# A two-layer language-model tower: who adds gathered expert rows, splits pieces and copies values between the attentions

### Which function is being tuned?

```python
h = h + L0_attn(layernorm(h))
h = h + L0_ffn(layernorm(h))      # top-2 of 8 experts, plus the shared expert
h = h + L1_attn(layernorm(h))     # causal
h = h + L1_ffn(layernorm(h))

# L0_ffn, end
combined = zeros.at[order].set(routed_out)                  # two bf16 rows a token
out = combined.reshape(-1, 2, dim).sum(axis=1) + relu(xf @ su.T)**2 @ sd.T

# L1_attn, start
q = x @ wq_lat @ wq_heads
k = x @ wk_lat @ wk_heads
v = x @ wv_lat @ wv_heads
att = softmax(where(causal, q @ k.T * SCALE, -inf)) @ v
```

### What does the change do?

The two gathered rows of a token are added by TensorE: a matmul with the bf16 identity accumulates them in PSUM, for batch 0 in four steps `cb` of two tiles each, for batch 1 in the same accumulation as the shared expert's second product. VectorE adds the PSUM result to `h`. For a piece ScalarE writes the first part from PSUM and, after the next piece's first part, the second part from the remainder; VectorE takes both differences, the first straight from PSUM. ScalarE copies the values. GpSimd makes no third parts; its bias adds come right after the gathers. In the order of steps, the first chunk's latents stand before the shared expert's second product of batch 1.

```diff
--- before.py
+++ after.py
@@ -112,7 +112,7 @@
 
 
 RINGED = ("max", "maxrow", "turn", "xot", "xpr", "xtr", "xgate", "xrank", "xeid",
-          "sup", "sdn", "pt", "pu", "pd", "ytr", "lat", "pc", "vv", "fmax")
+          "sup", "sdn", "pt", "pu", "pd", "ytr", "lat", "pc", "vv", "cb", "fmax")
 RING, WIDE = (4, 5, 7), (4, 5, 7, 0, 1, 2, 3, 6)
 
 
@@ -173,16 +173,16 @@
             out += r1[4:5]
         elif qq == -1:
             out += r1[5:] + [("xrow", 1)]
-        elif 0 <= qq - NQ0 - 3 < 8:
-            out.append(("comb", 0, qq - NQ0 - 3))
-    out += norm_steps(0) + shared[2][:up] + shared[3][:up] + lat[0][:2] + shared[2][up:]
-    stats, last = [norm_steps(1)[2 * c:2 * c + 2] for c in range(2)], norm_steps(1)[4:]
-    for c in range(2):
-        for half in range(2):
-            out += [("comb", 1, 4 * c + 2 * half + i) for i in range(2)] + stats[c][half:half + 1]
-        if c == 0:
-            out += lat[0][2:4] + shared[3][up:]
-    out += lat[0][4:] + last + lat[1] + lat[2]
+        elif qq in (NQ0 + 3, NQ0 + 5, NQ0 + 7, NQ0 + 9):
+            out.append(("cb", 0, (qq - NQ0 - 3) // 2))
+    stats, last = norm_steps(1)[:4], norm_steps(1)[4:]
+    out += norm_steps(0) + shared[2][:up] + shared[3][:up] + lat[0][:4]
+    for half in range(2):
+        out += [shared[2][up + half], stats[half]]
+    out += lat[0][4:]
+    for half in range(2):
+        out += [shared[3][up + half], stats[2 + half]]
+    out += last + lat[1] + lat[2]
     firsts = [("fmax", i) for i in range(Plan(1).nm)]
     out += lat[3][:4]
     for n, s in enumerate(lat[3][4:]):
@@ -421,7 +421,6 @@
         ih_mm, hi_in, imp_mm, imp_in = sem("ih_mm"), sem("hi_ready"), sem("imp_mm"), sem("imp_ready")
         sel_in, xc_mm, xc_in = sem("sel_ready"), sem("xc_mm"), sem("xc_ready")
         pc_mm, pc_f, pc_12, pc_3 = sem("piece_mm"), sem("piece_f"), sem("piece_12"), sem("piece_3")
-        pc_r = sem("piece_rest")
         pc_out = [sem(f"piece_out{a}") for a in range(NPS)]
         v_mm, v_in = sem("v_mm"), sem("v_ready")
         qk_in = [[sem(f"qk_in{l}{a}") for a in range(3)] for l in range(2)]
@@ -841,17 +840,13 @@
             for t in range(NT):
                 gather0(t)
             pool.wait_ge(w_l1, 16 * 11)
-            for q in range(16):
-                third_part(NPC0 + q, QW)
-                if q == 3:
-                    pool.wait_ge(mx_mm[0], STEPS[0].where[("sdn", NQ - 1, 1)][0] + 1)
-                    pool.wait_ge(pc_3, NPC0 + 4)
-                    nc.gpsimd.memset(ks[QROWS:QROWS + 1, 2, :, :], -1.0).then_inc(ones_in, 1)
-                    pool.wait_ge(ones_in, 3)
-                elif q == 7:
-                    batch_bias(0)
-                elif q == 11:
-                    batch_bias(1)
+            batch_bias(0)
+            pool.wait_ge(biased, 6)
+            pool.wait_ge(mx_mm[0], STEPS[0].where[("sdn", NQ - 1, 1)][0] + 1)
+            nc.gpsimd.memset(ks[QROWS:QROWS + 1, 2, :, :], -1.0).then_inc(ones_in, 1)
+            pool.wait_ge(ones_in, 3)
+            batch_bias(1)
+            pool.wait_ge(pc_3, NPC0 + 16)
             for a in range(NPS):
                 pool.wait_ge(pc_out[a], 16 * (NPC0 + 16) // NPS)
             attention_pool(1)
@@ -966,8 +961,11 @@
 
                 def statistics_of(i, b, c, half):
                     t0 = 4 * c + 2 * half
-                    if i == 1:
-                        dve.wait_ge(comb0, 8 * b + t0 + 2)
+                    if i == 1 and b == 0:
+                        dve.wait_ge(comb0, t0 + 2)
+                    elif i == 1:
+                        bank, n = steps.bank_uses(("sdn", 2 * b + c, half))
+                        dve.wait_ge(free[bank], n)
                     else:
                         bank, n = steps.bank_uses(("xpr", b, c, half))
                         dve.wait_ge(free[bank], n)
@@ -1105,33 +1103,30 @@
                         nc.vector.tensor_scalar(xrow[:, TOP0 * t, :], xn[:, 8 * b + t, :], gk0[:, 8 * b + t, 0:1], None,
                                                 ALU.mult).then_inc(xrow_in[0], 1)
 
-                def combine0(b, i):
-                    t = 8 * b + i
-                    bank, n = steps.bank_uses(("sdn", t // 4, (t // 2) % 2))
-                    dve.wait_ge(free[bank], n)
-                    dve.wait_ge(yg_in[t % 8], 16 * TOP0 * (t // 8 + 1))
-                    link(nc.vector.tensor_tensor(h[:, t, :], yg0[:, t % 8, 0, :], h[:, t, :], ALU.add))
-                    nc.vector.tensor_tensor(h[:, t, :], yg0[:, t % 8, 1, :], h[:, t, :], ALU.add).then_inc(comb0, 1)
-
-                def rest_of_piece(q):
+                def add_experts(b, i, k, bank):
+                    t = 8 * b + 2 * i
+                    done, n = steps.bank_uses(("sdn", t // 4, i % 2))
+                    dve.wait_ge(free[done], n)
+                    dve.wait_ge(mx_mm[0], k + 1)
+                    hc = h[:, t:t + 2, :]
+                    nc.vector.tensor_tensor(hc, ps[:, bank, :].rearrange("p (t d) -> p t d", t=2), hc, ALU.add)\
+                      .then_inc(comb0, 2)
+                    dve.wait_ge(comb0, t + 2)
+                    dve.sem_inc(free[bank], 1)
+
+                def rest_of_piece(q, bank):
+
+                    a, scale = (NPC0 + q) % NPS, 0.25 if q % 4 < 2 else 1.0
+                    dve.wait_ge(pc_f, NPC0 + q + 1)
+                    nc.vector.scalar_tensor_tensor(rem[:, a, :], ps[:, bank, :], scale, parts[:, a, 0, :],
+                                                   ALU.mult, ALU.subtract).then_inc(free[bank], 1)
+
+                def last_of_piece(q):
 
                     a = (NPC0 + q) % NPS
-                    dve.wait_ge(pc_f, NPC0 + q + 1)
-                    dve.wait_ge(pc_3, NPC0 + q - NPS + 1)
-                    nc.vector.tensor_tensor(rem[:, a, :], qf[:, a, :], parts[:, a, 0, :], ALU.subtract).then_inc(pc_r, 1)
-                    dve.wait_ge(pc_r, q + 1)
-                    nc.vector.tensor_copy(parts[:, a, 1, :], rem[:, a, :]).then_inc(pc_12, 1)
-
-                def keep_values(c, half, k, bank):
-                    n = 4 * c + 2 * half
-                    dve.wait_ge(mx_mm[0], k + 1)
-                    for t in range(2):
-                        ins = nc.vector.tensor_copy(
-                            vaug[:, 4 * (n // 8):4 * (n // 8) + 4, n % 8 + t, :, 0:HD],
-                            ps[:, bank, t * D:(t + 1) * D].rearrange("p (g j r) -> p g j r", g=G4, j=G4))
-                    ins.then_inc(v_in, 1)
-                    dve.wait_ge(v_in, 6 + 2 * c + half + 1)
-                    dve.sem_inc(free[bank], 1)
+                    dve.wait_ge(pc_12, NPC0 + q + 1)
+                    nc.vector.tensor_tensor(parts[:, a, 2, :], rem[:, a, :], parts[:, a, 1, :], ALU.subtract)\
+                      .then_inc(pc_3, 1)
 
                 nc.vector.memset(r_scan[:, :, 0:16], 0.0)
                 for what, *i, at in steps.all:
@@ -1165,16 +1160,18 @@
                         pair_weights0(*i)
                     elif what == "pu":
                         pair_square(*i)
-                    elif what == "comb":
-                        combine0(*i)
+                    elif what == "cb":
+                        add_experts(*i, *at[:2])
                     elif what == "ystat":
                         statistics_of(1, *i)
                     elif what == "ynorm":
                         normalize_of(1, *i)
                     elif what == "pc":
-                        rest_of_piece(*i)
-                    elif what == "vv":
-                        keep_values(*i, *at[:2])
+                        rest_of_piece(*i, at[1])
+                        if i[0] % 4:
+                            last_of_piece(i[0] - 1)
+                    elif what == "vv" and i[1] == 0:
+                        last_of_piece(4 * i[0] + 3)
                     elif what == "xpick":
                         pick_of(*i)
                     elif what == "xrank":
@@ -1415,11 +1412,24 @@
                 def piece_parts(q, k, bank):
                     s, a, scale = NPC0 + q, (NPC0 + q) % NPS, 0.25 if q % 4 < 2 else 1.0
                     act.wait_ge(mx_mm[0], k + 1)
-                    act.wait_ge(pc_r, q - NPS + 1) if q >= NPS else act.wait_ge(pc_12, NPC0)
                     act.wait_ge(pc_out[a], 16 * (s // NPS))
-                    nc.scalar.activation(qf[:, a, :], ps[:, bank, :], ACT.Copy, scale=scale)
                     nc.scalar.activation(parts[:, a, 0, :], ps[:, bank, :], ACT.Copy, scale=scale).then_inc(pc_f, 1)
-                    act.wait_ge(pc_f, s + 1)
+
+                def middle_part(q):
+                    a = (NPC0 + q) % NPS
+                    bank, n = steps.bank_uses(("pc", q))
+                    act.wait_ge(free[bank], n)
+                    nc.scalar.activation(parts[:, a, 1, :], rem[:, a, :], ACT.Copy).then_inc(pc_12, 1)
+
+                def keep_values(c, half, k, bank):
+                    n = 4 * c + 2 * half
```

(32 more changed lines are left out.)

### What did one profiled run look like?

How to read it: one execution, slowest core, us unless ns; L and a number is a source line. 1 busy time by engine, 2 the same in 40 slices (tenths; PEclk the granted TensorE clock), 3 DMA queues, 4 the chain that set the end, 5 groups by cost and what they waited for, 6 DMA issues and landing times.

```text
span 1022.7 us, 15887 instructions
## 1 busy us (share of the span) xinstructions
PE 829.1 (81%) x5248; PEld 486.9 (48%) x5248; DVE 672.4 (66%) x1615; ACT 505.3 (49%) x793; POOL 372.4 (36%) x437
## 2 busy tenths in 40 slices
PE   2948889999899776974889999999977499998800
PEld 1424333333476654632344444444533488987700
DVE  3997767777336768697888888888454633346523
ACT  1402156776634677252146666666653256665500
POOL 7776200000007445656122222222116674065165
PEclk9969789999979899997779999999978599999955
DMA  5116825232422344128656666785005899799553
GB/s 149 25 62 92 194 54 80 42 56 27 134 101 85 93 124 114 47 96 152 116 69 144 143 130 114 134 166 145 2 1 219 323 298 282 243 296 277 183 164 103
DMA packets 133216, 135.01 MB, mean 132 GB/s; under 512 B 13936, under 2 KB 116624, under 8 KB 131984
## 3 DMA queue, kind: packets, MB, share of 16 engines
q1 hardware_dynamic: 124032, 107.77, 42.5%
q0 software_dynamic: 9104, 26.23, 8.9%
HBM read 74.03 MB, written 65.82 MB: 137 GB/s over the span
## 4 chain that ended last, share of the span: by engine, by line
PE 58%; DVE 14%; POOL 9%; issue 6%; DMA 6%; ACT 3%; SPq 2%; DVEq 0%; POOLq 0%; ACTq 0%
PE ps L1656 11%; PE ps L1678 9%; PE ps L1639 8%; PE ps L1594 6%; PE ps L1605 5%; POOL sorted_x L787 3%; POOL oN L868 3%; DMA ks<-k_parts 3%; PE ps L1581 3%; PE ps L1779 2%; PE ps L1712 2%; PE ps L1769 2%; PE ps L1666 2%; POOL sorted_x L812 2%; DVE mA L928 2%
## 5 line engine op out<-in xcount | busy, mean ns | idle before, releaser
L1331 ACT ACTIVATE arena<-ps 128x1024 f32<-128x1024 f32 (+5 forms) x288 | 241.0, 881 | 163.1 <-PE ps L1639 161.9
L1678 PE MATMUL ps<-ks,arena 96*128 96x307 bf16 (+4 forms) x640 | 184.0, 337 | 26.5 <-DMA ks<-k_parts 18.6
L1639 PE MATMUL ps<-arena,ks 97*128 97x512 bf16 (+5 forms) x576 | 156.1, 357 | 4.3 <-DMA arena<-mT 4.1
L928 DVE TENSOR_REDUCE mA<-ps 128x1 f32<-128x512 f32 (+3 forms) x216 | 135.4, 665 | 29.0 <-PE ps L1683 20.2
L1656 PE MATMUL ps<-arena 128*32 128x512 f32 (+5 forms) x1152 | 136.7, 547 | 1.8 <-ACT arena L1331 0.6
L1678 PEld LDWEIGHTS ps<-ks,arena 96*128 96x128 bf16 x640 | 57.8, 99 | 152.9 <-issue 47.7
L928 DVE TENSOR_REDUCE mbf<-ps 128x1 bf16<-128x307 f32 x256 | 103.6, 471 | 22.9 <-PE ps L1678 22.2
L1261 DVE COPY tail<-wbig 128x512 f32 x128 | 56.5, 441 | 81.2 <-issue 51.9
L868 POOL DMA_INDIRECT oN<-sorted_y,wk_sb x64 | 61.9, 968 | 95.5 <-DMA sorted_y<-tail 65.6
L754 POOL TENSOR_TENSOR post<-eps 128x1 f32<-128x1 f32 x64 | 12.3, 193 | 195.4 <-ACT arena L1331 195.4
L1594 PE MATMUL ps<-tail 128*128 128x128 f32 x512 | 70.2, 281 | 8.9 <-issue 5.1
(11 more groups left out here) (223 smaller groups left out, 1402.3 us busy)
## 6 DMA issues: line engine op xcount, KB each, us to landing
ks<-sorted_x SPq DMA_DIRECT2D x64, 256.0 KB, 4.0
sorted_y<-tail SPq DMA_DIRECT2D x64, 256.0 KB, 3.4
sorted_x<-wk_sb SPq DMA_DIRECT2D x10, 1280.0 KB, 9.2
arena<-q_parts SPq DMA_DIRECT2D x96, 128.0 KB, 5.3
wbig<-in_e_w SPq DMA_DIRECT2D x8, 1024.0 KB, 16.7
q_parts<-arena SPq DMA_DIRECT2D x16, 384.0 KB, 2.6
ks<-k_parts SPq DMA_DIRECT2D x48, 128.0 KB, 8.0
sorted_x<-wk_sb SPq DMA_DIRECT2D x2, 1792.0 KB, 11.5
```

What stands on the lines that cost most here:

```text
L928: nc.vector.tensor_reduce(o, ps[:, bank, 0:per * w].rearrange("p (j k) -> p j k", j=per), AX.X, ALU.max).then_inc(free[bank], 1)
L1331: nc.scalar.activation(pT[0:n, g % 2, 2 * pair:2 * pair + 2, 0:w], ps[0:n, 2 * pair:2 * pair + 2, 0:w], ACT.Exp).then_inc(p_in[layer], 1)
L1639: mm = pe.matmul(ps[0:n, 2 * pair + j, 0:w], ks[0:QROWS + 1, a, hd, c * chunk:c * chunk + n], qs[0:QROWS + 1, a, hd, qh * QW + q0:qh * QW ...
L1678: mm = pe.matmul(ps[:, bank, j * w:(j + 1) * w], qs[0:QROWS, a, hd + j, qt * P:(qt + 1) * P], ks[0:QROWS, a, hd + j, k0:k0 + w], start=(j ...
```

### How fast was the old version?

| | us |
|---|---|
| time, median of 3 runs | 1018.73 (1015.79 to 1020.38) |
| profiled execution, its own time | 1024.56 |
| its span | 1022.7 |
| PE / PEld busy | 829.1 / 486.9 |
| DVE busy | 672.4 |
| ACT busy | 505.3 |
| POOL busy | 372.4 |

### What did the forecast say?

The prediction took the stretch between the two attentions to bind, VectorE and GpSimd making the pieces in lockstep before the loads. It summed -11 - 4 + 3 = -12 us to 1006.5 us, between 999 and 1014.5.

### What happened to the run time?

Change in run time: +0.33%.

Over 20 runs each the kernel took 1019.62 us before and 1023.15 us after: a ratio of 1.0033 (1.0018 to 1.0048), about 3.4 us slower. The forecast was 1006.5 us. The traced executions took 1024.56 us before and 1024.41 us after, so the two traces are alike in length and don't hold those 3.4 us.

The account below looks back on a forecast made before the run.

Parts of the forecast that it names:

- the pace: Pieces between the attentions: ScalarE, about 1.2 us a piece, stays below TensorE, busy 12.0 of 15 us, which sets the pace.
- The 12.3 us of GpSimd: Chain to the ninth piece: third parts (7.2 us) and bias add (5.1 us) leave; with ScalarE and VectorE work put back, -11 us.
- The loop over pairs: Loop over expert pairs: eight combines of two 0.42 us adds become four PSUM adds of about 0.7 us, -4 us.
- The strongest rival: Gathers, one every 2.5 us per token, hold TensorE in pair loop and before pieces, some 16 us; 1025 us; slower: 0.05.
- The give-back of 3 us: TensorE waits for the last gathered rows; the early 5.1 us bias add runs beside VectorE's subtractions: +3 us, an estimate.
- the second load: After the pieces: the load of about 15.5 us, first maxima and second load move earlier as a whole.

### Why was the prediction wrong?

**The main cause.** TensorE came later, and slower, to the work that everything else waits for. The first piece that the loads of the next attention wait for is the ninth. From the shared expert's product to the matmuls of that piece TensorE needed 58.5 us after the change instead of 49.3, 9.2 us more; from there to the first load it took 4.4 instead of 11.4 us, 7.0 us less. Of the 9.2 us, 4.3 are latent matmuls at a reduced granted clock (6.2 and 5.4 us a group instead of 3.67), 1.7 the new matmuls with the identity, and some 3 longer waits, above all for ScalarE's copies of the transposed rows (xT), without which the next chunk's latent matmuls can't start. These copies stood in ScalarE's queue behind other work. Ahead of the second chunk TensorE was idle for 4.1 us: the copy stood behind the square root of the second norm, and ScalarE waited 2.8 us for VectorE's statistics. These came late because the changed order puts the last shared product right ahead of the norm, and because VectorE was held for 5.2 us beside GpSimd's bias adds. Ahead of the third chunk TensorE was idle for 2.7 us: there the copy stood behind the second part and the value copies that the change had moved to ScalarE. With only the next chunk's transposes, and so their copies, put ahead of all that, TensorE was at the ninth piece after 49.8 us, every latent group took 3.6 to 3.7 us, and the kernel took 1011.4 us, 0.990 of before instead of 1.003; that is the forecast's direction and most of its size.

**The step that failed** was the pace: the prediction said that ScalarE, with about 1.2 us a piece, stays below TensorE, which then sets the pace, and so it booked 11 us at the pieces as won. For waits of TensorE on ScalarE, and for a lower clock behind them, it had no term, nor for the 1.7 us of identity matmuls ahead of the pieces. The sum for ScalarE was right (0.59 + 0.63 us measured), and ScalarE was busy 6.6 of 15 us. But a share of busy time says nothing of what stands ahead of what in a queue: TensorE lost 9.2 us ahead of the ninth piece. With only the value copies put back on VectorE a chunk fell from 14.1 to 10.9 us on TensorE, and the kernel took 1021.3 us, ratio 0.9998 (0.9974 to 1.0021).

**The 12.3 us of GpSimd**, its third parts and a bias add, did leave the chain of waits, but the 11 us forecast from them were 7.0 between the ninth piece's matmuls and the first load. With TensorE's 9.2 us more, the first load went out 2.2 us later after the shared product (62.9 against 60.7 us).

**The loop over pairs** was forecast at -4 us and gave 3.0: from the first gather to the next shared product 25.4 instead of 28.4 us, in traces that wander by 1 us there. With the adds back on VectorE that stretch took 27.4 us and the kernel was slower still, 1.0072 of before. The strongest rival, TensorE held some 16 us by the gathers, did not come true: TensorE waited for gathered rows once in the traced loop, 1.2 us, and not at all in batch 1. (The gathers come every 1.25 us, two to a tile of 128 tokens; the 2.5 us are for a tile, not for a token.) That the time measured lies near the rival's 1025 us is chance.

**The give-back of 3 us**, for TensorE's wait for the last gathered rows and for the early bias add together, was right in size by luck. The wait for rows did not show. The bias add alone cost about that much in its stretch: with both bias adds moved behind the twelfth piece the stretch from the shared product to the first load fell from 62.9 to 59.9 us, while the kernel's time did not show it beyond its interval (1.0018, 0.9991 to 1.0046). It acted by delaying the second norm, and with it the first wait for xT.

**Left out** was the last piece. The forecast let the second load move with the rest; but the last piece's last difference now follows four maxima in VectorE's queue, and the second load starts 32.3 instead of 30.6 us after the first. With it put ahead, 30.0 us; the time (1.0010, 0.9976 to 1.0043) does not tell it from the change.

**Open.** The stretch from the first gather to the second load is 0.9 us longer in the one pair of traces, the time 3.4 us (1.8 to 4.9), and the two traced executions took the same time. Where the rest lies was not found. No run moved the square root alone, so its share in the 4.1 us rests on ScalarE's timeline; nor did a run keep the clock up with the waits left in.

### What carries over to other kernels?

When work moves to an engine that is far from full, look at what it will stand ahead of in that engine's queue, not at the busy time alone: a copy that another engine waits for belongs ahead of copies that are not waited for yet, and ahead of steps that will themselves wait. A wait of TensorE costs more than its length where the granted clock falls behind it; price both. And before a long chain is shortened, follow the next-longest chain through every queue that the change touches.

### What did the runs show of the hardware?

After waits of 2.7 to 4.1 us the granted clock was 0.58 to 0.67 of full over the latent matmuls, between the two levels of 1.2 and 2.4 GHz, against 1.00 in the kernel before, behind waits of 0.8 to 1.4 us (windows over these matmuls in the changed kernel):

```profile
core 0: us, PE busy (x) PEld busy (x) DVE busy (x) ACT busy (x) POOL busy (x), PEclk, DMA share, GB/s
443.00:449.00 6.00, 6.00 (x8) 2.51 (x9) 1.92 (x6) 0.60 (x1) 3.94 (x2) 0.58 0.00 1
...
458.00:463.20 5.20, 5.20 (x9) 2.16 (x10) 0.00 (x0) 0.60 (x1) 0.00 (x0) 0.67 0.10 34
```

It did not fall each time: with the bias adds moved, one group ran in 3.67 us, at 1.00, behind a wait of 2.73 us.

VectorE's difference of two SBUF operands took 5.19 us beside GpSimd's two bias adds (4.67 us in all) and 0.68 us alone, while in the run with the transposes moved a difference with one operand in PSUM, begun beside GpSimd's second pair of bias adds, was not held (0.68 us at 444.6 us). The Trainium skill (SBUF — State Buffer, "SBUF: two separate sides") says that a VectorE operation with two SBUF inputs and a GpSimd operation that reads SBUF lock one port pair for a whole instruction; the trace agrees. In the changed kernel the wait lasted over both GpSimd instructions; with the transposes moved, two differences of SBUF operands beside the second pair of bias adds took 1.78 and 2.24 us, one to each add. GpSimd's adds in the changed kernel:

```profile
429.83 4.67 POOL L832 TENSOR_TENSOR h<-h,bp_sb 128x1024 f32<-128x1024 f32 x2
```
